# Attention weights in a four-layer graph network: turned blocks in rows of 32 words, direct weights read from PSUM

## The edit

- `turn` writes the turned squares in another order, so that a row of 32 words lies together; `mirror_weights` reads it in that order, in four operations of 128 columns instead of one of 512.
- The direct weights take the exponentials from PSUM, not from `e_t`; PSC is now applied in the copy to `hi1` and in the subtraction that makes `lo1`. Scores for a bank wait until the weights have read it; ScalarE's copy to `e_t` no longer waits for the weights.
- The mirrors follow four steps behind, not three. In groups after the first, every second outer step sums its mirror in bank 6, not 7, unless the group is about to end, and `add_mirror` reads that bank; it comes before `weights_low` in VectorE's program.
- Two loads for the last layer move from the sync engine's queue to ScalarE's, and such loads are described in 4-byte words.

```diff
@@ -287,9 +287,10 @@
         inner = [g > 0 and j < (g + 1) * GB and j % GB < GB - 1 for g, j in order]
+        opens = [n for n in range(NS) if order[n][1] == order[n][0] * GB] + [NS]
         n_outer = [sum(outer[:n]) for n in range(NS + 1)]
         n_inner = [sum(inner[:n]) for n in range(NS + 1)]
-        LAG = 3
+        LAG = 4
@@ -300,6 +301,17 @@
+        def mirror_bank(n):
+            g = order[n][0]
+            return 6 if g > 0 and n_outer[n] % 2 and n + LAG < opens[g + 1] - 1 else 7
+        def sums_in(bank, n):
+            return max([n_outer[o] + 1 for o in range(n) if outer[o] and mirror_bank(o) == bank] + [0])
         def first_block(n):
@@ -311,7 +323,6 @@
-        opens = [n for n in range(NS) if order[n][1] == order[n][0] * GB] + [NS]
@@ -404,7 +415,7 @@
             src = at_t[2 * p + (k[0] == "2")].rearrange("p (h k s) c -> s p h k c", h=2, s=2)[k[1] == "2"]
-            eng.dma_start(homes[kept[p]["a" + k]], src).then_inc(raw_loaded[k], 16)
+            eng.dma_start(homes[kept[p]["a" + k]].bitcast(F32), src.bitcast(F32)).then_inc(raw_loaded[k], 16)
@@ -534,13 +545,6 @@
                     read_pair(n_outer[n] // 2)
-                if n == NB // 2:
-                    sp.wait_ge(sem["hnt_ready"], NB)
-                    load_raw(sp, 0, "22")
-                if n == opens[4] + LAG + 1:
-                    sp.wait_ge(sem["pv1_done"], opens[4])
-                    sp.wait_ge(sem["pv2_done"], place[opens[4] - 1] + 1)
-                    load_raw(sp, 0, "12")
@@ -1028,23 +1032,23 @@
                 k = first_block(n) * P
-                nc.vector.scalar_tensor_tensor(p1[n % 2][:, k:GW], chunk1[c % 3][:, r, k:GW], EDGE * ATTN_EPS, e_t[n % 2][:, k:GW],
+                nc.vector.scalar_tensor_tensor(p1[n % 2][:, k:GW], chunk1[c % 3][:, r, k:GW], EDGE * ATTN_EPS, ps[:, 4 + n % 2, k:GW],
                                                ALU.add, ALU.mult).then_inc(sem["p1_done"], 1)
                 k = first_block(n) * P
-                nc.vector.tensor_tensor(lo1[n % 2][:, k:GW], p1[n % 2][:, k:GW], hi1[n % 2][:, k:GW],
-                                        ALU.subtract).then_inc(sem["lo1_done"], 1)
+                nc.vector.scalar_tensor_tensor(lo1[n % 2][:, k:GW], p1[n % 2][:, k:GW], PSC, hi1[n % 2][:, k:GW],
+                                               ALU.mult, ALU.subtract).then_inc(sem["lo1_done"], 1)
                 since(dve, sem["written"], 16 * (m // 2 - 1))
-                nc.vector.transpose(turned[m // 2 % 2].rearrange("p (b j s q) -> p s q b j", b=4, s=2, j=32)[:, m % 2],
-                                    e_t[n % 2].rearrange("p (q b i) -> p q b i", q=GB, b=4)).then_inc(sem["turned"], 1)
+                nc.vector.transpose(turned[m // 2 % 2].rearrange("p (b s q j) -> p s b q j", b=4, s=2, j=32)[:, m % 2],
+                                    e_t[n % 2].rearrange("p (q b i) -> p b q i", q=GB, b=4)).then_inc(sem["turned"], 1)
@@ -1056,10 +1060,12 @@
                     dve.wait_ge(back_loaded[o // 2 % 2], 64 * (o // 4 + 1))
-                    nc.vector.scalar_tensor_tensor(out.rearrange("p (q j) -> p q j", q=GB),
-                                                   chunk2[c % 3][:, :, r * P:(r + 1) * P], EDGE * ATTN_EPS,
-                                                   back[o // 2 % 2].rearrange("p (j s q) -> p s q j", s=2, q=GB)[:, o % 2],
-                                                   ALU.add, ALU.mult).then_inc(sem["p2_done"], 1)
+                    came = back[o // 2 % 2].rearrange("p (a s q j) -> p s q a j", a=4, s=2, q=GB)
+                    for q in range(GB):
+                        last = nc.vector.scalar_tensor_tensor(out[:, q * P:(q + 1) * P].rearrange("p (a j) -> p a j", a=4),
+                                                              chunk2[c % 3][:, q, r * P:(r + 1) * P].rearrange("p (a j) -> p a j", a=4),
+                                                              EDGE * ATTN_EPS, came[:, o % 2, q], ALU.add, ALU.mult)
+                    last.then_inc(sem["p2_done"], 1)
                 else:
@@ -1074,10 +1080,10 @@
                 if g == 0:
-                    nc.vector.tensor_copy(acc[:, j, :], ps[:, 7, 0:D + 1]).then_inc(sem["acc_added"], 1)
+                    nc.vector.tensor_copy(acc[:, j, :], ps[:, mirror_bank(n), 0:D + 1]).then_inc(sem["acc_added"], 1)
                 else:
                     dve.wait_ge(sem["acc_added"], m - NB + (g + 1) * GB)
-                    nc.vector.tensor_tensor(acc[:, j, :], acc[:, j, :], ps[:, 7, 0:D + 1], ALU.add).then_inc(sem["acc_added"], 1)
+                    nc.vector.tensor_tensor(acc[:, j, :], acc[:, j, :], ps[:, mirror_bank(n), 0:D + 1], ALU.add).then_inc(sem["acc_added"], 1)
@@ -1259,11 +1265,11 @@
                     turn(n + 1)
-                if n + 1 < NS:
-                    weights_low(n + 1)
                 for o in mirrors_at(n - 1):
                         add_mirror(o)
+                if n + 1 < NS:
+                    weights_low(n + 1)
                 if n == NS - 1:
@@ -1460,7 +1466,6 @@
                 if n >= 2:
-                    act.wait_ge(sem["p1_done"], n - 1)
                     if outer[n - 2]:
@@ -1472,7 +1477,7 @@
                 k = first_block(n) * P
-                nc.scalar.activation(hi1[n % 2][:, k:GW], p1[n % 2][:, k:GW], ACT.Copy).then_inc(sem["hi1_done"], 1)
+                nc.scalar.activation(hi1[n % 2][:, k:GW], p1[n % 2][:, k:GW], ACT.Copy, scale=PSC).then_inc(sem["hi1_done"], 1)
@@ -1523,6 +1528,13 @@
                     exps(n + 2)
+                if n == NB // 2:
+                    act.wait_ge(sem["hnt_ready"], NB)
+                    load_raw(act, 0, "22")
+                if n == opens[4] + LAG + 1:
+                    act.wait_ge(sem["pv1_done"], opens[4])
+                    act.wait_ge(sem["pv2_done"], place[opens[4] - 1] + 1)
+                    load_raw(act, 0, "12")
                 for g, i in tail_at(n, act=True):
@@ -1704,6 +1716,7 @@
                 since(pe, sem["exp_done"], n - 1)
+                since(pe, sem["p1_done"], n - 1)
                 if g == 0:
@@ -1745,16 +1758,19 @@
                     pe.wait_ge(sem["p2_done"], place[[o for o in range(n) if inner[o]][-1]] + 1)
+                since(pe, sem["acc_added"], sums_in(6, n))
                 for b in mirror_blocks(n):
                 (g, j), m = order[n], place[n]
-                bank, blocks = (7, mirror_blocks(n)) if outer[n] else (j % GB, mirror_blocks(n))
+                bank, blocks = (mirror_bank(n), mirror_blocks(n)) if outer[n] else (j % GB, mirror_blocks(n))
                 pe.wait_ge(sem["lo2_done"], m + 1)
                 if outer[n]:
-                    since(pe, sem["acc_added"], n_outer[n])
+                    since(pe, sem["acc_added"], sums_in(bank, n))
+                    if bank == 6:
+                        pe.wait_ge(sem["p2_done"], place[max(o for o in range(n) if inner[o])] + 1)
                     if n_outer[n] == 0:
```

## What the kernel has to compute

```python
h = jnp.maximum(_layernorm(x, axis=-1), 0.0)
...
h = x @ weight
norm = jnp.linalg.norm(h, axis=1, keepdims=True)
h_norm = h / jnp.maximum(norm, NORM_EPS)
sim = h_norm @ h_norm.T
attn_logits = sim / TAU + jnp.log(adj + EPS)
attn = jax.nn.softmax(attn_logits, axis=1)
out = attn @ h + bias
```

## Where the time went without the edit

| | us |
|---|---|
| median of 3 runs (1390.68 to 1391.58) | 1391.24 |
| the profiled execution's own time | 1395.27 |
| its span | 1393.5 |
| busy: PE / DVE / ACT / POOL | 1281.8 / 1082.5 / 630.8 / 364.4 |
| PE / DVE / ACT / POOL busy in 880 to 920 us | 38.78 / 39.10 / 25.37 / 12.24 |
| PE / DVE / ACT / POOL busy in 1040 to 1080 us | 35.53 / 38.96 / 23.45 / 10.22 |

### Its profile

One profiled execution on the slowest core, in us unless ns is written; L12 is line 12 of the kernel. 1 busy time (PEld: TensorE's weight loads), 2 busy tenths in 40 slices (PEclk: granted clock), 3 DMA queues, 4 the chain that ended last, 5 costly groups with the idle time before them and its releaser, 6 DMA issues.

```text
span 1393.5 us, 26288 instructions
## 1 busy us (share of the span) xinstructions
PE 1281.8 (92%) x9548; PEld 947.2 (68%) x9548; DVE 1082.5 (78%) x1937; ACT 630.8 (45%) x1480; POOL 364.4 (26%) x422
## 2 busy tenths in 40 slices
PE   4899999989999999999989998998979877999998
PEld 3678888864555555566666775676756555778887
DVE  6889888968355555599999989989979898876642
ACT  3577544726222222465546655656545545311111
POOL 1000000022322223232222332332222221365443
PEclk8999999999999999999999999999999999999999
DMA  9999999720111110245434543444434221542500
GB/s 227 246 327 317 353 382 389 300 91 16 61 62 61 56 51 1 77 137 176 154 102 144 160 151 115 152 129 144 159 108 151 87 73 61 154 114 61 144 24 24
DMA packets 122895, 199.90 MB, mean 143 GB/s; under 512 B 13200, under 2 KB 83856, under 8 KB 122768
## 3 DMA queue, kind: packets, MB, share of 16 engines
q1 hardware_dynamic: 119696, 196.13, 44.7%
q10 hardware_dynamic: 3072, 2.10, 0.5%
HBM read 147.85 MB, written 50.33 MB: 142 GB/s over the span
## 4 chain that ended last, share of the span: by engine, by line
PE 55%; DVE 23%; issue 9%; DMA 5%; ACT 3%; POOL 2%; SPq 1%; ACTq 0%; DVEq 0%; POOLq 0%
PE ps L1801 10%; PE ps L1601 8%; PE ps L1602 8%; PE ps L1563 7%; PE ps L1564 7%; DVE ring L1046 4%; DVE ring L1059 4%; PE ps L1713 4%; DMA acc<-in_adj 3%; DVE ring L1031 3%; PE ps L1699 3%; PE ps L1700 3%; DVE hs L1038 2%; PE ps L1762 2%; DMA turned_dram<-ring 1%
## 5 line engine op out<-in xcount | busy, mean ns | idle before, releaser
L683 POOL TENSOR_TENSOR ring<-ring 128x512 f16<-128x512 f32 (+1 forms) x133 | 145.7, 1100 | 376.9 <-ACT ring L1482 373.4
L1563 PE MATMUL ps<-val_hi,ring 128*128 128x257 f16 x1024 | 225.9, 273 | 0.0
L1564 PE MATMUL ps<-val_lo,ring 128*128 128x256 f16 x1024 | 225.9, 273 | 0.0
L1713 PE MATMUL ps<-hnt 128*128 128x512 f16 (+3 forms) x864 | 200.0, 368 | 0.0
L1601 PE MATMUL ps<-ring,acc 128*128 128x512 fp8e4 x512 | 195.1, 381 | 3.7 <-DVE acc L922 3.6
L1602 PE MATMUL ps<-ring,acc 128*128 128x512 fp8e4 x512 | 195.0, 381 | 0.0
L1699 PE MATMUL ps<-val_hi,ring 128*128 128x257 f16 x490 | 135.7, 277 | 62.9 <-DVE acc L1080 36.7
L785 DVE STREAM_TRANSPOSE ring<-acc 128x1024 uint8<-128x1024 uint8 x128 | 151.5, 1219 | 33.8 <-DMA acc<-in_adj 33.7
L1482 ACT ACTIVATE ring<-ring 128x512 f16<-128x512 f32 (+1 forms) x133 | 77.6, 593 | 162.6 <-DVE ring L1059 141.8
L1699 PE MATMUL ps<-val_hi,hs 128*128 128x257 f16 x534 | 146.3, 274 | 0.9 <-DVE hs L1038 0.9
L1730 PE MATMUL ps<-val_hi,hs 128*128 128x257 f16 x534 | 146.0, 273 | 0.0
(11 more groups left out here) (234 smaller groups left out, 2431.2 us busy)
## 6 DMA issues: line engine op xcount, KB each, us to landing
acc<-in_adj SPq DMA_DIRECT2D x256, 256.0 KB, 8.5
turned_dram<-ring SPq DMA_DIRECT2D x56, 512.0 KB, 2.9
ring<-turned_dram SPq DMA_DIRECT2D x224, 128.0 KB, 2.8
at_dram<-ring SPq DMA_DIRECT2D x32, 512.0 KB, 9.1
ring<-at_dram SPq DMA_DIRECT2D x64, 256.0 KB, 3.4
ring<-at_dram SPq DMA_DIRECT2D x24, 512.0 KB, 3.9
ring<-at_dram SPq DMA_DIRECT2D x10, 1024.0 KB, 9.3
val_lo<-at_dram SPq DMA_DIRECT2D x4, 1024.0 KB, 10.2
```

Source lines behind the costliest of these rows:

```text
L1563: nc.tensor.matmul(ps[:, k % 8, 0:D + 1], lhs, val_hi0[:, t, 0:D + 1], start=(t == 0), stop=False)
L1564: last = nc.tensor.matmul(ps[:, k % 8, 0:D], lhs, val_lo0[:, t, :], start=False, stop=(t == NB - 1))
L1713: last = nc.tensor.matmul(ps[:, 4 + n % 2, k:GW], hnt[:, a, c, j * P:(j + 1) * P], hnt[:, b, c, g * GW + k:(g + 1) * GW], start=(c == 0 an ...
```

## On the chip

New time over old: 0.968, so faster.

The changed kernel took 1346.65 us (median of 4 runs, 1344.02 to 1349.27) against 1391.17 us (median of 4 runs of the kernel before): 44.5 us less, a ratio of 0.968 with a 95% interval of 0.9658 to 0.9702. The forecast was 1361 us, 1343 to 1380.

What follows compares the result with a forecast made beforehand. TensorE was taken to bound undisturbed attention steps at 3.93 us, and a late VectorE the loaded ones. Of 59.9 us of TensorE waiting, half, 30 us, was taken as won: 1361 us, range 1343 to 1380.

Steps and rivals of the forecast that it cites:

- undisturbed outer step: Attention stage: an outer step without extra VectorE work takes 3.93 us, filled by TensorE's six score and 24 weighted matmuls.
- loaded steps: Attention steps where VectorE also has normalisation, masks or group sums: 4.3 to 6 us, TensorE waiting 59.9 us in all.
- the half that was forecast: TensorE's wait before its first mirrored matmul in attention: half of 59.9 us taken as won, 30 us.
- the order of words: VectorE's turning in attention outer steps: rows of 32 adjacent words instead of words 32 bytes apart, about 0.4 us less.
- The mask product was to lose up to 0.25 us: VectorE in outer steps: one product of 1077 ns becomes four of 282 ns that overlap, 0 to 0.25 us less.
- 45 to 100 us in all: VectorE's saving, 0.4 to 0.9 us in each of 112 outer steps, counting only in steps above 3.93 us.
- its new form: VectorE's low part, 892 ns as a subtraction, may lose some overhead: 0 to 0.25 us less.
- the attack on the 35.0 us: TensorE's wait on sums that free bank 7: two banks, earlier sum and one more step of lag attack it directly.
- The way to a slower end: Turning stays at 1106 ns, four mask products cost 1128, score banks release later: about 1398 us; chance of slower 0.06.

## Review

### Why the prediction was right, and where its sum was off

Four operations of VectorE matter here. The "turning" (`turn`) turns a block's 32 x 32 squares for the mirror. The "mask product" (`mirror_weights`) multiplies a mirror by its masks. The "low part" (`weights_low`) subtracts the high half of a direct product from the product. The "sum" (`add_mirror`) adds a bank of mirrored products to `acc` and so frees the bank.

The main cause of the 44.5 us is that VectorE, for whose work TensorE waited in the longer attention steps (41.8 of its 59.9 us of waiting were for sums), lost work and waiting in two ways. Moving the sum ahead of the low part in VectorE's program took 23.5 us off the old kernel by itself (1391.26 to 1367.76 us). The new order of the turned words, with its four mask products, took 18.1 us off by itself (1391.01 to 1372.96 us). Taken out of the changed kernel alone, the first cost 18.6 us and the second 12.1.

**Right: what bounds the stage.** The prediction said that TensorE fills an undisturbed outer step of 3.93 us and waits in loaded steps, those in which VectorE has other work too, because VectorE is late. In the changed kernel undisturbed steps still take 3.93 us, 31.7 us of VectorE's idle time now stand in front of its direct weights (9.1 before), and TensorE's wait before the first mirrored matmul fell from 59.9 to 27.7 us, close to the half that was forecast. The half itself was a guess: the sum did not work it out from the time that VectorE was to save, so that it came this close is partly luck.

**Right: the price of the order of words.** The turning was to lose 0.4 us; it went from 1106 to 702 ns once it wrote 32 adjacent words instead of words 32 bytes apart. The mask product was to lose up to 0.25 us; one of 1077 ns became four of 282 that overlap and take 0.89 us together. VectorE was to save 45 to 100 us in all; its busy time fell by 59.5. But the forecast counted the order of words as the main term, and alone it won only 18.1 us: the low part behind it reached GpSimd's subtraction earlier, waited longer, and grew from 892 to 992 ns.

**Wrong: why the low part gets shorter.** The prediction gave the low part up to 0.25 us for its new form. With the direct weights made the old way and a plain subtraction in the changed kernel, the mean was 814 ns against 813, and the time 1347.48 against 1346.65 us, not told apart. It is the place that counts. The low part reads two SBUF tensors, and in a step of the old kernel it started while GpSimd's subtraction ran and ended 0.55 us after that one's end, 0.96 us in all (so did 91 of the 123 low parts on 512 elements, 0.53 to 0.56 us after); behind the sum it starts as GpSimd is done and takes 0.69. With the sum moved and nothing else changed the mean was 729 ns; with the sum moved back in the changed kernel it was 991. The page before showed the low part at 892 ns, while VectorE's direct mask product on as many elements in order took 684; that was a wait, not an overhead, and it was not read as one.

**Wrong: what frees the mirror banks.** The prediction named the second bank, the earlier sum and the longer lag together as the attack on the 35.0 us that TensorE waited for sums (and 6.8 more in the first group). The earlier sum did it alone: in the old kernel with nothing else changed, TensorE no longer waited for a sum at all. With both banks but the sum behind the low part it waited 26.5 us for sums; with one bank and the earlier sum, none, at 1348.96 us. The second bank moved nothing that can be measured. Whether the move wins more by the shorter low part or by the earlier sum was not tried apart; both come from the same two swapped calls.

**Off: the size, 44.5 us for 30.** The wait that was to be halved did fall by 32.2 us. What the sum left out is that TensorE's busy time could fall as well. From the first exponential of the attention to the last, TensorE stood idle for 64.7 us before and 30.4 after, 34.3 less, and its matmuls were busy for 534.4 and 522.8 us, 11.7 less; together these are the 46.0 us by which the stage is shorter in the two profiled executions. Part of the 11.7 is the clock. In stretches of 5 us, busy time times the missing share of the granted clock adds up to some 6 us in the old kernel, an estimate, and to nothing in the changed one; the rest was not taken apart. The old kernel's clock fell behind four stretches in which TensorE stood, near 662, 747, 1040 and 1167 us. The longest began with a load. The sync engine issued a load of 1 MB for the last layer at 1027.68 us; the next load on that queue took 3.27 us to issue where others took 0.43, the reads of turned blocks came behind it, and VectorE stood 4.57 us:

```profile
1027.68 0.54 SPq L407 DMA_DIRECT2D val_lo<-at_dram  x1
1028.32 3.27 SPq L487 DMA_DIRECT2D ring<-at_dram  x1
1031.68 1.81 SPq L511 DMA_DIRECT2D ring<-turned_dram  x4
...
1037.96 1.08 DVE L1059 SCALAR_TENSOR_TENSOR ring<-ring 128x512 f32<-128x512 fp8e4 x1 [4.57 <-DMA ring<-turned_dram]
```

Stretches of the old kernel's span follow: us, busy time of PE, PEld, DVE, ACT and POOL, granted clock, DMA share, GB/s.

```profile
1030.00:1035.00 5.00, 5.00 (x36) 3.33 (x35) 3.32 (x8) 2.35 (x5) 1.39 (x1) 1.00 1.10 320
1035.00:1040.00 5.00, 0.53 (x5) 0.22 (x3) 2.04 (x3) 0.93 (x2) 0.22 (x1) 0.98 0.53 152
1040.00:1045.00 5.00, 4.00 (x16) 2.38 (x17) 5.00 (x6) 3.82 (x8) 2.09 (x2) 0.50 0.37 111
1045.00:1050.00 5.00, 5.00 (x33) 3.28 (x31) 5.00 (x10) 2.44 (x4) 1.16 (x1) 0.84 0.77 249
```

TensorE did 0.53 us of work in 5, and in the next 5 us its granted clock was 0.50, the lower level of 1.2 GHz. The two steps around took 7.86 and 6.14 us, not 3.93, and more than the 4.3 to 6 us that the prediction gave for loaded steps. Neither half of the gain removes this stall: with only the sum moved these steps took 8.02 and 5.74 us, with only the new order of words 7.82 and 6.13. Three steps of lag put back into the changed kernel, with the load on ScalarE's queue, gave steps of 6.60 and 5.15 us there, brought VectorE's wait for turned blocks from 0.7 back to 11.8 us and lengthened the stage by 5.6 us. With four steps of lag the changed kernel has no such stretch there. The move of the loads to ScalarE's queue, and their description in 4-byte words, were not tried alone, so how the cure divides between loads and lag stays open.

**Right: not slower.** The way to a slower end needed a turning that stays at 1106 ns and mask products that do not overlap; neither held. Scores that wait for the weights to have read their bank cost nothing that can be measured: with the weights read from SBUF again, and this wait gone, the kernel took 1347.48 us.

### What to carry to other kernels

An operation that takes longer than its like on as many elements either walks memory in another order, as the turning and the mask product did here, or waits inside its busy time, as the low part did. To tell which, put the other engines' rows beside it, above all GpSimd's, and see whether it ends a fixed time after one of theirs. Two swapped calls in one engine's program were worth more here (23.5 us) than a shorter operation in front of the wait (18.1 us), part of whose saving went into a longer wait. When waits are counted, look also at the granted clock behind the longest of them.

### What the runs showed of the hardware

- An operation on VectorE with two SBUF inputs (low part) that starts during a GpSimd subtraction ends 0.53 to 0.56 us after it (91 cases in the kernel before), so it took 0.96 and 1.01 us in the two steps shown, against 0.69 in the clear; a sum with one input in SBUF and one in PSUM took 0.38 us in the same place.
- A turning of 128 x 512 words took 1106 ns with words written 32 bytes apart and 702 ns with rows of 32 adjacent words (the order in which it reads runs of 32 words changed with it). The Trainium skill, page "SBUF — State Buffer", section "Door 1: The DMA port swizzle", speaks of 16-byte cachelines in SBUF and of a penalty for each access that crosses to a new line; these two rows agree in direction.
- Four operations of 282 ns on 128 columns each took 0.89 us one behind another, about 0.20 us for each further one.
